# DLRM tower on one core: the last chunk's layers in two halves of 64 rows, in two column tiles

**Trace summary.** How to read it: one execution, slowest core, us unless ns; L and a number is a source line. 1 busy time by engine, 2 the same in 40 slices (tenths; PEclk the granted TensorE clock), 3 DMA queues, 4 the chain that set the end, 5 groups by cost and what they waited for, 6 DMA issues and landing times.

```text
span 153.2 us, 5890 instructions
## 1 busy us (share of the span) xinstructions
PE 142.8 (93%) x2359; PEld 116.1 (76%) x2359; DVE 92.7 (61%) x205; ACT 77.4 (51%) x205; POOL 100.6 (66%) x107
## 2 busy tenths in 40 slices
PE   5899999999999999999999999999995999788694
PEld 4588666876686667888888888879893998767592
DVE  1799999999999965566692223952409041223711
ACT  5244766766575616667674245771617154254110
POOL 0777777777777777777777777777777777720000
PEclk9999999999999999999999999999999599999999
DMA  3899999999997897544334333343344333320000
GB/s 68 252 221 217 228 239 227 251 234 246 258 245 202 208 200 182 167 116 116 109 113 115 105 108 109 104 117 105 111 112 113 111 110 108 116 77 4 4 0 5
DMA packets 9805, 21.96 MB, mean 143 GB/s; under 512 B 3530, under 2 KB 4302, under 8 KB 9699
## 3 DMA queue, kind: packets, MB, share of 16 engines
q0 software_dynamic: 4944, 13.51, 33.9%
q1 hardware_dynamic: 4233, 7.96, 21.7%
q10 hardware_dynamic: 600, 0.11, 0.4%
HBM read 21.56 MB, written 0.00 MB: 141 GB/s over the span
## 4 chain that ended last, share of the span: by engine, by line
PE 87%; ACT 5%; DVE 3%; issue 2%; ACTq 1%; DVEq 0%
PE gram L418 16%; PE turned L418 15%; PE gram L472 14%; PE turned L443 12%; PE p L498 8%; PE gram L478 6%; PE p L507 4%; ACT front L595 3%; PE turned L576 2%; PE spare L520 2%; PE turned L408 1%; DVE front L776 1%; PE gram L530 1%; PE gram L583 1%; PE p L514 1%
## 5 line engine op out<-in xcount | busy, mean ns | idle before, releaser
L396 POOL DMA_INDIRECT rows<-tables,idx x95 | 92.6, 975 | 32.1 <-issue 27.7
L758 DVE COPY front<-turned 128x256 f32<-128x256 f32 (+1 forms) x56 | 22.3, 401 | 30.1 <-PE turned L443 28.1
L595 ACT ACTIVATE front<-turned 128x256 f32<-128x256 f32 (+1 forms) x56 | 21.6, 390 | 26.9 <-PE turned L443 25.6
L595 ACT ACTIVATE small_hi<-front 125x256 fp32r<-125x256 f32 x48 | 19.8, 424 | 16.3 <-PE turned L418 8.6
L443 PE MATMUL turned<-ident,rows 64*128 64x64 f32 x412 | 24.5, 236 | 1.0 <-ACT front L595 0.9
L739 DVE TENSOR_SCALAR one_hot<-turned,small_rows_sb 125x512 fp32r<-125x512 f32 x32 | 23.7, 740 | 1.0 <-PE turned L408 1.0
L472 PE MATMUL gram<-front 128*64 128x64 f32 x576 | 24.0, 236 | 0.0
L443 PEld LDWEIGHTS turned<-ident,rows 64*128 64x128 f32 x412 | 17.1, 138 | 6.5 <-ACT front L595 1.8
L472 PEld LDWEIGHTS gram<-front 128*64 128x64 f32 x576 | 20.4, 147 | 1.9 <-issue 0.2
L748 DVE TENSOR_TENSOR small_lo<-front,small_hi 125x256 fp32r<-125x256 f32 x48 | 19.7, 410 | 0.0
L418 PE MATMUL gram<-one_hot,small_hi 125*128 125x512 f32 x48 | 16.7, 428 | 0.0
(11 more groups left out here) (72 smaller groups left out, 143.0 us busy)
## 6 DMA issues: line engine op xcount, KB each, us to landing
front<-small_tables SPq DMA_DIRECT2D x6, 448.0 KB, 16.0
sp_rows<-tables SPq DMA_DIRECT2D x128, 1.0 KB
front<-tables SPq DMA_DIRECT2D x4, 448.0 KB, 30.6
rows<-tables,idx POOLq DMA_INDIRECT x95, 5.9
front<-small_tables SPq DMA_DIRECT2D x4, 224.0 KB, 5.0
w_sb<-w SPq DMA_DIRECT2D x1, 512.0 KB
w_sb<-w_pairs SPq DMA_DIRECT2D x9, 48.0 KB
front<-small_tables SPq DMA_DIRECT2D x4, 104.0 KB
```

Source lines behind the costliest of these rows:

```text
L396: pool.indirect_dma_start(rows[:, p % ROW_PAIRS, n, :], None, tables, bass.IndirectOffsetOnAxis(its, 0)).then_inc(row_in[p % ROW_PAIRS][n] ...
L595: return nc.scalar.activation(dst, src, ACT.Copy)
L758: nc.vector.tensor_copy(gathered_half(p, i, 1), turned_half(p, i, 1)).then_inc(parts_dve, 1)
```

**Timings so far.**

| | before |
|---|---|
| time, median of 3 runs | 154.44 us (153.63 to 156.54) |
| the profiled execution: its time | 154.96 us |
| its span in the profile | 153.2 us |
| TensorE busy | 142.8 us (93%) |
| VectorE, ScalarE, GpSimd busy | 92.7, 77.4, 100.6 us |
| share of TensorE in the chain that ended last | 87% |
| granted TensorE clock, 119.4 to 122.9 us / nearly all else | half / full |
| last products of group 15 end at | 141.88 us |
| idle TensorE in 133 to 142 us | 1.1 of 9.0 us |

**Reference program.**

```python
e = jnp.stack([tbl_f[ids[:, f]] for f in range(32)], axis=1)   # [512, 32, 256]
iu, ju = jnp.triu_indices(32, k=1)
z = jnp.einsum('bnd,bmd->bnm', e, e)[:, iu, ju]                # [512, 496]
h = jnp.concatenate([z, dense_ctx], axis=1)                    # [512, 512]
h = jnp.maximum(h @ W_top1 + b_top1, 0.0)                      # 512
h = jnp.maximum(h @ W_top2 + b_top2, 0.0)                      # 256
y = h @ W_top3                                                 # [512, 1]
```

**Modification.** The first two groups of the last chunk (64 rows) get a pass of their own: flip, pairs and pack in group 14, the first layer in group 15, second and third layer while VectorE flips the rest. Flips, pair copies and transposes of both passes still work on the whole chunk; only 64 columns are taken from there on. In both passes the two big layers write their 128 outputs as two column tiles of 64. The fillers of groups 14 and 15 and those behind the last products are gone; so is a wait of VectorE ahead of its first cast (`ids_few_r`).

```diff
-    FILLERS = 6
-    PACKS = ((6, 0), (10, 0), (12, 3))
-    FIRSTS = (((6, 1), (6, 2), (6, 3)), ((10, 1), (10, 2), (10, 3)), ((13, 0), (13, 1), (13, 2)))
-    FIRST_STEPS = (0, 1, 3, 4)
+    PACKS = ((6, 0), (10, 0), (12, 3), (14, 3))
+    FIRSTS = (((6, 1), (6, 2), (6, 3)), ((10, 1), (10, 2), (10, 3)), ((13, 0), (13, 1), (13, 2)), ((15, 0), (15, 1)))
+    FIRST_STEPS = ((0, 1, 3, 4),) * 3 + ((0, 2, 4),)
-    FLIPS = (5, 9, 12)
+    FLIPS = (5, 9, 12, 14)
+
+    PASSES = 5
...
 # TensorE
+            def layer_block(c, to, w, n, its, first, last):
+
+                if c < CHUNKS - 1:
+                    return nc.tensor.matmul(to, w[:, n * P:(n + 1) * P], its, start=first, stop=last)
+                for m in range(2):
+                    done = nc.tensor.matmul(to[m * HP:(m + 1) * HP, :], w[:, n * P + m * HP:n * P + (m + 1) * HP], its,
+                                            start=first, stop=last)
+                return done
...
-                    if g == 0 and n or (g, n) in ((GROUPS - 2, 1), (GROUPS - 2, 2), (GROUPS - 1, 0)):
+                    if g == 0 and n:
                         keep_warm(UNIT_FILLERS)
...
             multiply(GROUPS - 1, 0, TPG)
-            keep_warm(FILLERS)
-            c = CHUNKS - 1
-            pe.wait_ge(y_ready, c)
+            second_layer(PASSES - 2)
+            c = PASSES - 1
+            pe.wait_ge(sums_act, GROUPS)
+            pe.wait_ge(sums_dve, GROUPS)
             for k in range(K1):
                 if k % 2 == 0:
                     pe.wait_ge(both_ready, c + 1 + k // 2)
                 last = nc.tensor.transpose(last_pack(k), packed_block(c, k), ident[:, :])
                 if k % 2:
                     last.then_inc(pack_done, 1)
+                if k == 1:
+                    third_layer(PASSES - 2)
             for k in range(K1):
                 pe.wait_ge((packed_act, packed_dve)[k // 2], (c + 1, 1)[k // 2])
                 for n in range(N1):
-                    last = nc.tensor.matmul(last_p1(n), w1_sb[:, k, n * P:(n + 1) * P], packed[:, k, :],
-                                            start=(k == 0), stop=(k == K1 - 1))
+                    last = layer_block(c, last_p1(n), w1_sb[:, k, :], n, packed[:, k, 0:HP], k == 0, k == K1 - 1)
                     if k == K1 - 1:
                         last.then_inc(p1_done, 1)
+            pe.wait_ge(y_ready, c)
...
 # ScalarE
+            finish_h1(PASSES - 2)
             copy_products(GROUPS - 1)
-            c = CHUNKS - 1
+            finish_h2(PASSES - 2)
+            c = PASSES - 1
             act.wait_ge(pack_done, c + 1)
             act.wait_ge(p1_done, c)
-            copy(packed[:, 0:K1 // 2, :], p1[:, 0:K1 // 2, :]).then_inc(packed_act, 1)
+            first = gram[:, 0, :, :].rearrange("p (k t) b -> p k (t b)", k=K1)[:, 0:K1 // 2, :]
+            copy(into_columns(c, packed[:, 0:K1 // 2, :]), its_columns(c, first)).then_inc(packed_act, 1)
+            finish_y(PASSES - 2)
...
 # VectorE
             dve.wait_ge(ids_few_in, 16)
-            dve.wait_ge(spread_ready, 1)
             nc.vector.tensor_copy(ids_few_r[:, :], ids_few[:, :]).then_inc(ids_few_ready, 1)
...
-            c = CHUNKS - 1
+            c = PASSES - 1
             flip(c, 0, FIRST_ROWS)
             pack_pairs(c, 0, HALF, 2 * c + 1)
             flip(c, FIRST_ROWS, F)
             pack_pairs(c, HALF, F - 1, 2 * c + 2)
```

More of the change, by code:

```diff
@@ L52, in dlrm_tower @@
     TPC = P // FPG
+    HALF_TILES = TPC // 2
     LOOKUPS = SMALL + len(EXTRA)
@@ L291, in pairs_out, with chunk_of, groups_of, width @@
             return both[:, c, x0 * HALF:x1 * HALF].rearrange("p (i s) -> p i s", s=HALF)
+        def chunk_of(c):
+            return min(c, CHUNKS - 1)
+        def groups_of(c):
+            return (GPC, 2 * GPC, 3 * GPC, 3 * GPC + GPC // 2, GROUPS)[c]
+        def width(c):
+            return P if c < CHUNKS - 1 else HP
+        def its_columns(c, x):
+            if c < CHUNKS - 1:
+                return x
+            t0 = (c - CHUNKS + 1) * HALF_TILES
+            return x.rearrange("p k (n t) -> p k n t", n=FPG)[:, :, :, t0:t0 + HALF_TILES]
+        def into_columns(c, x):
+            return x if c < CHUNKS - 1 else x[:, :, 0:HP].rearrange("p k (n t) -> p k n t", n=FPG)
+        def y_of(c):
+            if c < CHUNKS - 1:
+                return ordered(y[:, c * P:(c + 1) * P])
+            return ordered(y[:, (CHUNKS - 1) * P + (c - CHUNKS + 1) * HP:(CHUNKS - 1) * P + (c - CHUNKS + 2) * HP])
         def packed_block(c, k):
-            return both[:, c, k * P:(k + 1) * P]
+            return both[:, chunk_of(c), k * P:(k + 1) * P]
         def last_pack(k):
-            return (p1[:, k, :], spare[:, k, :])[k // 2]
+            return (gram[:, 0, :, :].rearrange("p (k t) b -> p k (t b)", k=K1), spare)[k // 2][:, k, :]
         def last_p1(n):
-            return turned[:, n // 2, n % 2, 0:P]
+            return turned[:, n // 2, n % 2, 0:HP]
         def last_p2(n):
-            return gram[:, n, 0:2, :].rearrange("p t b -> p (t b)")
-        last_p3 = p1[0:1, 0, :]
+            return (p1[:, 0, 0:HP], gram[:, 1, 0, 0:HP])[n]
+        last_p3 = spare[0:1, 0, 0:HP]
         def pair_runs():
@@ L373, in _ @@
                                      ).then_inc(sp_rows_in, 16)
-            sp.wait_ge(y_ready, CHUNKS)
+            sp.wait_ge(y_ready, PASSES)
             sp.dma_start(out, y[:, :]).then_inc(out_done, 16)
@@ L497, in first_layer @@
                     for k in range(K1):
-                        last = nc.tensor.matmul(p1[:, n, :], w1_sb[:, k, n * P:(n + 1) * P], packed[:, k, :],
-                                                start=(k == 0), stop=(k == K1 - 1))
+                        last = layer_block(c, p1[:, n, 0:width(c)], w1_sb[:, k, :], n, packed[:, k, 0:width(c)],
+                                           k == 0, k == K1 - 1)
                 if n1 == N1:
@@ L506, in second_layer @@
                     for k in range(N1):
-                        last = nc.tensor.matmul(p1[:, n, :], w2_sb[:, k, n * P:(n + 1) * P], h1[:, k, :],
-                                                start=(k == 0), stop=(k == N1 - 1))
+                        last = layer_block(c, p1[:, n, 0:width(c)], w2_sb[:, k, :], n, h1[:, k, 0:width(c)],
+                                           k == 0, k == N1 - 1)
                 last.then_inc(p2_done, 1)
@@ L513, in third_layer @@
                 for k in range(N2):
-                    last = nc.tensor.matmul(p1[0:1, 2, :], w3_sb[:, k:k + 1], h2[:, k, :],
+                    last = nc.tensor.matmul(p1[0:1, 2, 0:width(c)], w3_sb[:, k:k + 1], h2[:, k, 0:width(c)],
                                             start=(k == 0), stop=(k == N2 - 1))
@@ L552, in _ @@
                         multiply(g - 1, TPG * n // len(units), TPG * (n + 1) // len(units))
-                    for c in range(CHUNKS - 1):
+                    for c in range(PASSES - 1):
                         if (g, n) == PACKS[c]:
@@ L557, in _ @@
                             step = FIRSTS[c].index((g, n))
-                            first_layer(c, FIRST_STEPS[step], FIRST_STEPS[step + 1])
+                            first_layer(c, FIRST_STEPS[c][step], FIRST_STEPS[c][step + 1])
+                    for c in range(CHUNKS - 1):
                         if (g, n) == SECONDS[c]:
@@ L582, in _ @@
                 for n in range(N2):
-                    last = nc.tensor.matmul(last_p2(n), w2_sb[:, k, n * P:(n + 1) * P], h1[:, k, :],
-                                            start=(k == 0), stop=(k == N1 - 1))
+                    last = layer_block(c, last_p2(n), w2_sb[:, k, :], n, h1[:, k, 0:HP], k == 0, k == N1 - 1)
                     if k == N1 - 1:
@@ L588, in _ @@
                 pe.wait_ge((h2_ready, h2_dve)[k], (c + 1, 1)[k])
-                last = nc.tensor.matmul(last_p3, w3_sb[:, k:k + 1], h2[:, k, :], start=(k == 0), stop=(k == N2 - 1))
+                last = nc.tensor.matmul(last_p3, w3_sb[:, k:k + 1], h2[:, k, 0:HP],
+                                        start=(k == 0), stop=(k == N2 - 1))
             last.then_inc(p3_done, 1)
@@ L634, in copy_products @@
                 if g // GPC >= 2:
-                    act.wait_ge(flip_done, 2 * (g // GPC - 1))
+                    act.wait_ge(flip_done, 2 * (g // GPC - 1) if g < GROUPS - GPC // 2 else 2 * CHUNKS)
                 if is_wide(g):
@@ L645, in copy_packed @@
                     act.wait_ge(p1_done, c)
-                copy(packed[:, :, :], p1[:, :, :]).then_inc(packed_act, 1)
+                copy(into_columns(c, packed[:, :, :]), its_columns(c, p1[:, :, :])).then_inc(packed_act, 1)
             def finish_h1(c):
@@ L653, in finish_h1 @@
                 for n in range(N1):
-                    last = nc.scalar.activation(h1[:, n, :], p1[:, n, :], ACT.Relu, bias=b1_sb[:, n:n + 1])
+                    last = nc.scalar.activation(h1[:, n, 0:width(c)], p1[:, n, 0:width(c)], ACT.Relu,
```

(45 more changed lines are left out.)

**After the run.** Slower: a run takes 2.4% more time than it did.

The changed kernel takes 158.12 us (median of 4 runs, 156.70 to 158.39); the kernel before, on the same chip, 154.40 us (4 runs). The ratio is 1.0239, with a 95% interval of 1.0154 to 1.0324: the change is slower by about 2.4%, and whether by more than 2% is not settled. Ratios here leave out executions that took over 1.5% longer than the shortest of the same kernel, so they can differ a little from the quotient of the medians. The profiled execution took 158.25 us, its span is 156.4 us against 153.2 us before, 3.2 us more.

The account below looks back on a forecast made before the run. The prediction took the kernel's end to be bound by TensorE. From 154.4 us it took 2.4 off the tail, added 1.75 in groups 14 and 15 and took 0.4 off the start: 153.4 us, range 151.6 to 155.9.

Parts of the forecast that it names:

- 2.4 us off the tail: Last chunk's end: two big layers on 64 rows in two column tiles, third layer and activations shorter; 2.4 us less.
- 1.75 us into groups 14 and 15: Other half's pass enters groups 14 and 15, three filler sets go, about 1.0 us returns as waits; products end 1.75 us later.
- 0.4 us off the start: At the start the 0.48 us cast moves beside the rounding of the spread; 0.4 us earlier.
- the rest equal: Flips and pair copies before the tail keep width and length; the pass's second and third layer fit beside the flips.
- the fall of the clock: Group 14 without fillers gets gaps, clock falls to half; costs 1.5 to 3 us, giving 156 us; chance of slower 0.10.

**Why the prediction was wrong.**

The prediction was 153.4 us, in a range of 151.6 to 155.9 us, by four terms: 2.4 us off the tail, 1.75 us into groups 14 and 15, 0.4 us off the start, and the rest equal. The measured time is 158.12 us, outside the range and on the other side.

**The main cause.** TensorE ran out of instructions in the last products. Its instructions come in blocks of 256, and in the changed kernel one block covers almost exactly the products of group 15, which use it in 1.9 us; TensorE then stood idle for 2.13 us, and behind the stop its clock was at half from 146.9 to 150.3 us. What shows it: with 40 tiny matmuls on zeros (160 of TensorE's records) put far ahead of everything else, which move where the blocks start, the changed kernel took 155.06 us instead of 158.12, ratio 1.0041 instead of 1.0239; and with 28 of them the kernel before, in which no stop stood there, got one of 2.13 us in the same products and took 159.13 us, ratio 1.0341. So most of what was measured is not a property of the changed layers, but of the number of instructions ahead of them.

**The step that failed: groups 14 and 15, products end 1.75 us later. It was 4.96 us.** The step counted what comes into these groups (a pack and a first layer), what goes (three sets of fillers) and the waits that the fillers had covered. The supply of TensorE's instructions stood in it at nothing, and the fall of the clock was left out of the sum, as a rival case. The products ended at 141.88 us before and at 146.84 us after. Of the 4.96 us, 2.13 are the stop and 0.22 a second one in the products of group 14. Half clock from 136.6 to 140.1 us took 2.00 us for the products of group 14 instead of the 1.31 of before, 0.62 for eight transposes instead of 0.39, and 1.42 for half a first layer instead of 1.08: 1.3 us together. What is left is 1.35 us. That this is the forecast's 1.75 us less its 0.4 us for the start is luck. The changed kernel reached the products of group 13 at 128.41 us, 0.26 us later than the kernel before; then the kernel before lost more time in the second layer of chunk 2, to a stop of its own. The second part of that layer, before and after:

```profile
132.23 1.16 PE L507 MATMUL p<-h,w_sb 128*128 128x128 f32 x9 [0.77 <-issue]
```

```profile
131.65 0.07 issue
131.72 1.16 PE p L524 x9
```

From there to the end of the products the changed kernel took 5.47 us more. Without the stops and the half clock that is 1.86 us, near the 1.75 us: what the step did count, it had right.

**The tail, 2.4 us less: right in size, then partly given back.** It rested on the time of the products in two column tiles, 0.031 us an instruction. From the start of the last first layer to the end of the span the time went from 8.3 to 5.9 us. Between the end of the last products and that start, however, 3.0 us became 3.6 us: the second layer of the first half ran at half clock after the stop, 1.84 us, and the pack had to wait for it. In the changed kernel with the 40 tiny matmuls in front, with no stop in those products, it was 148.82 - 145.82 = 3.0 us again. The spans add up: 4.96 + 0.6 - 2.4 = 3.2 us.

**The start, 0.4 us less: wrong, about 0.1 us.** The cast did move: it began at 3.23 us instead of 3.92, and the first one-hot of VectorE at 4.77 instead of 5.40. VectorE's timeline after shows where that ended:

```profile
4.77 0.75 DVE L786 TENSOR_SCALAR one_hot<-turned,small_rows_sb 125x512 fp32r<-125x512 f32 x1 [1.12 <-PE turned L437]
...
7.73 0.48 DVE L795 TENSOR_TENSOR small_lo<-front,small_hi 125x256 fp32r<-125x256 f32 x1
```

The second `small_lo` began at 7.73 us, and at 7.80 before: a wait of VectorE for the first table's rounding (0.34 us) and slower steps around the two `idx_shared` took up the lead of 0.63 us. The read of the step was that a shorter chain to the first matmul shortens the lookups; but in the kernel after, the chain of waits goes by VectorE's one-hots and `small_lo` from 6.0 to 16.7 us, and VectorE had other things to wait for.

**The way to the other side.** The prediction named the fall of the clock in group 14 without fillers, at 1.5 to 3 us. It came in the profiled execution and cost 1.3 us. It is not the main cause of the result: with the fillers of group 14 back, the clock stayed up there and the kernel took 158.30 us, ratio 1.0272 (1.0171 to 1.0374), with a stop of 2.73 us in the last products. In a repeat of the changed kernel, without fillers, the clock stayed up there by itself; that execution took 157.84 us, with a stop of 2.40 us.

What stays open: how much of the remaining 0.4% (0.9998 to 1.0085) is the change itself, since in that run a stop of 1.88 us still stood in group 15. A kernel with the change and no stop at all wasn't made. One variant without the column tiles, in whose trace no such stop stands, took 157.67 us, ratio 1.0250; but its last first layer took 1.4 us more than in column tiles and the one in group 15 1.7 us more, so it does not answer this. What the stops cost in executions that were not profiled isn't known either.

**What to carry to other kernels.**

Count an engine's instructions, not only their time. Products of 32 output lanes made TensorE use up a block of instructions (1.9 us) faster than the next one came; where the profile shows idle time of an engine as "issue", count the records up to each such place, and if the counts differ by multiples of one number, as here by 256, suspect the supply of instructions. An edit ahead of such a stretch, even fillers at the start, moved the time of this kernel by 2 to 3%. So before a small edit is judged by its time, look whether such a stop has moved, and compare variants with a few tiny matmuls more or less in front. Check in the trace that such padding really counts: no-operations did not.

**What the runs showed of the hardware.**

- TensorE's instructions arrived as 16 KB packets of 256 records, each moved in 0.9 to 1.6 us. At the stops of 0.3 us and more TensorE went on 1.3 to 1.6 us after the end of the packet, and 2.6 to 5.2 us after it had entered the block before (6.2 us in one case). The products of 32 lanes use up a block in under 2 us.
- Only one block ahead was on its way: in the changed kernel each packet from 60 us on started 0.2 to 3.8 us after TensorE had entered the block before. The packet for the records behind 4801 started 1.84 us after, when record 4782 had just started.
- A stop of about 2 us was followed by half clock in the last stretch of each of the six traces that had one: the clock fell 0.3 us after TensorE went on in the changed kernel (stop of 2.13 us), 0.9 us after in the changed kernel with 40 tiny matmuls (1.88 us), 1.7 us after in the kernel before with 28 (2.13 us), 2.2 us after in a repeat of the changed kernel (2.40 us), and 0.6 and 1.0 us after with the fillers of group 14 back (2.73 and 2.19 us).
- A float32 matmul instruction with 128 x 128 weights took 0.110 us for 64 columns and 0.112 us for 128; in two column tiles of 64 outputs, with 64 columns, 0.034 us.
- `nop` on TensorE, as it was written here, left no record and moved no block.
